# Expert layer in sixteen half-token slots in a skewed order, unrolled, with the norms of the second half and the tail of the first inside it

### What does this kernel compute?

```python
# layer 0: by condition one of three small MLPs, then layer norm
out = where(c == 0, gelu(x @ w1_nr) @ w2_nr, where(c == 1, gelu(x @ w1_tsr) @ w2_tsr,
            gelu(gelu(x @ w1_sr) @ w2_sr) @ w3_sr))          # biases left out here
x = layernorm(x + out) * gamma + beta
# layer 1: layer norm, norm over a sample's tokens, style by subject, 8 experts
h = layernorm(x) * ln_g + ln_b
h = (h - h.mean(1)) * rsqrt(h.var(1) + 1e-08)
h = h * gamma_style[:, None, :] + beta_style[:, None, :]     # from a 4-product chain on the subject
gates, idx = top_k(softmax(h @ router_w), 2); gates /= gates.sum(-1)
hid = relu(einsum('nd,edf->nef', h, exp_w1) + exp_b1)        # 8 experts, 128 -> 512
eout = einsum('nef,efd->ned', hid, exp_w2) + exp_b2          # 512 -> 128
x = x + einsum('ned,ne->nd', eout, combine)
# layer 2: adapter 128 -> 32, expert by domain, 32 -> 128, residual, layer norm
# layer 3: rotation of each group of four features by angles theta and phi
```

### What does the change do?

The eight experts over all tokens become sixteen slots, each of one expert over one half. `SLOTS` gives the order, as (half, expert). Chunks are of 512 tokens, relu and PSUM buffers too; low parts are still made for two chunks at once (a pair). Split weights have six sets instead of two. All engines' expert code is unrolled, and the other stages are put between its steps:

- the norms, router and gates are made for each half separately, those of the second half between pairs 1 and 9 of the experts;
- inverse square roots of three of the four norms move from VectorE's chain of nine operations to one power on GpSimd (in the third norm, for the second half alone);
- the sum over experts is a DMA with accumulation, issued by GpSimd, except in three slots (`DIRECT`);
- the adapter for each sample is chosen before its product with the up weights (8 products instead of 18);
- the first half's adapter and last norm come inside the second half's last slots;
- gates are loaded by slot into a ring of four; small loads go to GpSimd's queue, the weights of layer 0 to ScalarE's, the expert weights are loaded in two parts.

```diff
+SLOTS = ((0, 0), (0, 1), (0, 2), (0, 3), (0, 4), (1, 0), (1, 1), (0, 5),
+         (1, 2), (0, 6), (1, 3), (0, 7), (1, 4), (1, 5), (1, 6), (1, 7))
+NW = 6
+NHID = 3
+NBUF = 4
+NRING = 4
+LAG = 4
+DIRECT = (AT[0, NE - 1], AT[1, NE - 2], AT[1, NE - 1])
+def high(u):
+    return u % 2 == 0 if u < 10 else u % 4 != 3
...
@@ GpSimd
+            def inverse_root(n, g):
+                count[0] += 1
+                pool.wait_ge(var_ready, count[0])
+                V.tensor_tensor(n.inv[:, gs[g]], n.v[:, gs[g]], expo[:], ALU.pow).then_inc(inv_ready, 1)
+            def add_out(s):
+                g, e = SLOTS[s]
+                pool.wait_ge(out_gated, s + 1)
+                if e == 0:
+                    pool.wait_ge(x2T_init, g + 1)
+                else:
+                    pool.wait_ge(out_added[g], 16 * e)
+                pool.dma_start(x2T[g], gated[s % NRING], accum_op=ALU.add).then_inc(out_added[g], 16)
...
@@ ScalarE
+            def relu(n):
+                u = n // 2
+                e = SLOTS[n // FC][1]
+                src, b = bank[HID_BANKS[n % 4]][:], bias_w[:, e, n % FC:n % FC + 1]
+                act.wait_ge(hid_mm, n + 1)
+                if u >= NHID:
+                    act.wait_ge(hid_lo, u - NHID + 1)
+                ins = A_(chunk(hid, n), src, ACT.Relu, bias=b)
+                if high(u):
+                    if u >= NBUF:
+                        act.wait_ge(hid_used, 2 * (u - NBUF) + 2)
+                    ins = A_(chunk(hidh, n), src, ACT.Relu, bias=b)
+                ins.then_inc(hid_f, 1)
...
@@ VectorE
+            def split_hidden(u):
+                dve.wait_ge(hid_f, 2 * u + 2)
+                if u >= NBUF:
+                    dve.wait_ge(hid_used, 2 * (u - NBUF) + 2)
+                if not high(u):
+                    casts[0] += 1
+                    V.tensor_copy(hidh[u % NBUF][:], hid[u % NHID]).then_inc(hid_hi, 1)
+                    dve.wait_ge(hid_hi, casts[0])
+                V.tensor_tensor(hidl[u % NBUF][:], hid[u % NHID], hidh[u % NBUF][:].bitcast(F32),
+                                ALU.subtract).then_inc(hid_lo, 1)
...
+            for u in range(NU):
+                split_hidden(u)
+                if u == 0:
+                    weights_low(1, (1,))
+                    combine(0)
+                if u == 1:
+                    weights_low(2)
+                    root = first_stats(1)
+                    first_rows(1, root)
+                if u == 2:
+                    root = second_stats(1, root)
+                if u == 3:
+                    weights_low(3)
...
+                if u == 4:
+                    gate_out(0)
+                    weights_low(4)
+                if u == 5:
+                    turned_stats(1)
+                    root = variance(n3, 1, TOK_EPS, lng2[:])
+                    gate_out(1)
+                if u == 6:
...
+                    style_factors(1)
+                if u == 7:
+                    gate_out(2)
+                    dve.wait_ge(hs_ready[1], 1)
+                    split_styled(1)
+                if u == 8:
+                    best_logits(1)
+                if u == 9:
+                    gate_out(3)
+                    combine(1)
...
+                if u == 29:
+                    root = last_stats(0)
+                if u >= 11 and u % 2 == 1:
+                    s = (u - 3) // 2
+                    gate_out(s)
+                    if s in DIRECT:
+                        add_direct(s)
+                if u == 30:
+                    dve.wait_ge(rot_done, 16)
+                    last_rows(0, root)
+            gate_out(NS - 1)
+            root = last_stats(1)
+            last_rows(1, root)
...
@@ TensorE
+            spare_products(SPARE_BANK, 14, ident)
...
+            route(0)
+            for n in range(NCH + LAG):
+                if n < NCH:
+                    hidden(n)
+                if n >= LAG:
+                    output(n - LAG)
+                if n == 6:
+                    turn_gates(0)
+                if n == 11:
+                    to_features(1)
+                    pe.wait_ge(combT_ready, 1)
+                    start_sum(1)
+                if n == 17:
+                    route(1)
...
+                if n == 54:
...
+                    adapter_down(0, x2T[0])
+                    pe.wait_ge(combT_ready, 2)
+                    token_rows(0, x2T[0])
+                if n == 58:
+                    adapter_up(0)
...
+            adapter_down(1, last, first=False)
+            token_rows(1, last, first=False)
+            adapter_up(1)
```

More of the change, by code:

```diff
@@ L88, in sem @@
             return ctx.enter_context(nc.semaphore(name))
[L90 to L102, removed]
+        bank = [ctx.enter_context(nc.psum_tensor(f"bank{i}", [P, GT], F32)) for i in range(8)]
+        HID_BANKS = (0, 1, 2, 3)
+        OUT_BANKS = (4, 5)
+        Y_BANKS = ((4, 5), (6, 6))
+        TURN_BANKS = ((5, 3), (6, 6))
+        LOGIT_BANKS = (7, 6)
+        STYLE_BANK = START_BANK = COMB_BANK = 7
+        ADAPT_BANK = DOWN_BANK = 6
+        SUM_BANKS = (7, 4)
+        SPARE_BANK = 2
         xf = sb("xf", [P, NB * T])
@@ new lines, in build, with flat @@
+        hid = [w2m_rows[:, i * 2 * GT:(i + 1) * 2 * GT] for i in range(NHID)]
+        hidh = [sb(f"hidh{i}", [P, 2 * GT], F32R) for i in range(NBUF)]
+        hidl = [sb(f"hidl{i}", [P, 2 * GT], F32R) for i in range(NBUF)]
+        gates01 = xb[:].rearrange("p b t -> p (b t)")
+        gs = [slice(g * G, (g + 1) * G) for g in range(NG)]
+        half = [slice(h * GT, (h + 1) * GT) for h in range(NG)]
+        def flat(t3, g):
+            return t3[:, gs[g], :].rearrange("p b n -> p (b n)")
+        gates = [gates01[:, half[0]], gates01[:, half[1]], flat(cg, 0), flat(cg, 1)]
@@ L291, in build @@
         combT_ready = sem("combT_ready")
+        gates_stored = [sem(f"gates_stored{h}") for h in range(NG)]
+        ld_gates = [sem(f"ld_gates{i}") for i in range(NRING)]
         x2T_mm = sem("x2T_mm")
@@ L303, in build @@
         hid_used = sem("hid_used")
[L304 to L305 removed]
         out_gated = sem("out_gated")
+        out_added = [sem(f"out_added{g}") for g in range(NG)]
+        out_sum = sem("out_sum")
         down_mm = sem("down_mm")
@@ L361, in _ @@
         def _(sp):
-            sp.dma_start(xf[:, 0:GT], x_feat[:, 0:GT]).then_inc(ld_xf0, 16)
-            sp.dma_start(xf[:, GT:], x_feat[:, GT:]).then_inc(ld_xf1, 16)
-            sp.dma_start(wl0[:, 4:9, :], w_l0[:, 4:9, :]).then_inc(ld_wl0b, 16)
+            for g in range(NG):
+                sp.dma_start(xf[:, half[g]], x_feat[:, half[g]]).then_inc(ld_xf[g], 16)
             sp.dma_start(wsm[:], w_small).then_inc(ld_small, 16)
@@ L377, in _ @@
[L377 to L391, removed]
+            sp.dma_start(w1raw[:, 0:2, :], w1[:, 0:2, :]).then_inc(ld_first[0], 16)
+            sp.dma_start(w2raw[:, 0:2, :], w2[:, 0:2, :]).then_inc(ld_first[1], 16)
+            sp.dma_start(w1raw[:, 2:NE, :], w1[:, 2:NE, :]).then_inc(ld_rest[0], 16)
@@ L393, in _ @@
+            for s in range(2, AT[1, 0]):
+                load_gates(s)
+            store_gates(1)
+            for s in range(AT[1, 0], NS):
+                load_gates(s)
+                if s == AT[1, 0] + 3:
+                    spread_rotation()
+            sp.wait_ge(res_ready[0], 1)
+            sp.dma_start(out[:, gs[0], :], res[:, gs[0], :]).then_inc(stored, 16)
             for i in range(2):
@@ new lines, in first_sum, with styled, normed @@
+            def first_sum(g):
+                act.wait_ge(x2T_mm, g + 1)
+                A_(x2T[g], bank[START_BANK][:], ACT.Copy).then_inc(x2T_init, 1)
+            def styled(g, samples, done):
+                act.wait_ge(style_mul, g + 1)
+                for b in samples:
+                    ins = A_(hs[:, b, :], turned_part(b), ACT.Identity,
+                             bias=addT[:, b:b + 1], scale=mulT[:, b:b + 1])
+                ins.then_inc(done, 1)
+            def normed(g):
+                act.wait_ge(nmr_ready, 1)
+                for b in range(g * G, (g + 1) * G):
+                    ins = A_(z[:, b, :], x1[:, b, :], ACT.Identity, bias=nmr[:, b:b + 1], scale=n2.inv[:, b:b + 1])
+                ins.then_inc(z_ready[g], 1)
@@ L550, in _ @@
-            with act.Fori(1, LAST - 1, 2) as e:
-                expert(e, 1)
-                expert(e + 1, 0)
-            act.wait_ge(w_few, NE)
-            for k in range(CL):
-                act.wait_ge(hid_lo, last_slot(k, NHID))
-                relu_last(k)
-            bring_in(ACT.Gelu)
-            for g in range(NG):
-                act.wait_ge(down_mm, g + 1)
-                A_(gT[0:A, g * GT:(g + 1) * GT], bank[DOWN_BANKS[g]][0:A, :], ACT.Gelu,
-                   bias=col(C_DB, A)).then_inc(g_ready, 1)
@@ new lines, in biased, with masked @@
+            def biased(g):
+                dve.wait_ge(ld_xf[g], 16)
+                for b in range(g * G, (g + 1) * G):
```

(254 more changed lines are left out.)

856 lines of the change are left out of this document (345 added, 511 removed).

### What does the profiler show before the change?

The page is one execution under the profiler, slowest core; times in us unless marked ns, Lnnn a source line. Parts: engine busy times, 40 slices in busy tenths (PEclk is TensorE's granted clock), DMA queues, the critical chain, the costliest instruction groups (busy, mean ns, idle before and its releaser), DMA issues.

```text
span 159.3 us, 2203 instructions
## 1 busy us (share of the span) xinstructions
PE 144.1 (90%) x674; PEld 112.5 (71%) x674; DVE 128.6 (81%) x378; ACT 86.5 (54%) x113; POOL 2.5 (2%) x12
## 2 busy tenths in 40 slices
PE   7999899799969999999999999999999999999500
PEld 7444698688948778888888888888888888555400
DVE  3049487999999997699698796996996998928994
ACT  3195389614232666855857677577559576810100
POOL 0000000000400000000000000000000000000000
PEclk9999999857995699999999999999999999999975
DMA  4799800000000730830040030030300300000011
GB/s 136 276 409 440 350 6 0 0 0 0 4 0 5 238 157 18 256 135 1 0 132 0 0 132 0 10 121 0 107 25 0 132 0 0 0 6 0 0 66 66
DMA packets 3816, 12.85 MB, mean 81 GB/s; under 512 B 824, under 2 KB 1232, under 8 KB 3424
## 3 DMA queue, kind: packets, MB, share of 16 engines
q1 hardware_dynamic: 3088, 12.20, 20.5%
q10 hardware_dynamic: 720, 0.55, 1.2%
HBM read 12.18 MB, written 0.57 MB: 80 GB/s over the span
## 4 chain that ended last, share of the span: by engine, by line
PE 75%; DVE 19%; DMA 3%; issue 1%; ACT 0%; DVEq 0%
PE pair L1077 9%; PE pair L1080 9%; PE pair L1078 9%; PE pair L1088 8%; PE pair L1090 8%; PE pair L1089 8%; PE pair L969 5%; DVE n_st L683 3%; PE pair L990 3%; DVE branch L940 3%; DMA wl<-w_l 3%; PE pair L977 2%; DVE n_mv L689 2%; PE pair L1056 2%; PE pair L988 1%; DVE x L823 1%
## 5 line engine op out<-in xcount | busy, mean ns | idle before, releaser
L501 ACT ACTIVATE w2m<-pair,bias 128x1024 f32<-128x1024 f32 x28 | 31.3, 1117 | 25.5 <-PE pair L1080 24.7
L736 DVE TENSOR_TENSOR hidl<-w2m,hidh 128x1024 fp32r<-128x1024 f32 x28 | 34.2, 1223 | 7.8 <-ACT hidh L505 7.3
L1077 PE MATMUL pair<-hsh,w1h 128*128 128x512 f32 x56 | 23.4, 419 | 0.0
L1080 PE MATMUL pair<-hsl,w1h 128*128 128x512 f32 x56 | 23.1, 413 | 0.0
L1078 PE MATMUL pair<-hsh,w1l 128*128 128x512 f32 x56 | 22.8, 407 | 0.0
L1088 PE MATMUL pair<-hidh,w2h 128*128 128x512 f32 x56 | 22.1, 395 | 0.0
L1089 PE MATMUL pair<-hidh,w2l 128*128 128x512 f32 x56 | 22.0, 392 | 0.0
L1090 PE MATMUL pair<-hidl,w2h 128*128 128x512 f32 x56 | 22.0, 392 | 0.0
L505 ACT ACTIVATE hidh<-pair,bias 128x1024 fp32r<-128x1024 f32 x14 | 15.5, 1106 | 0.0
L1080 PEld LDWEIGHTS pair<-hsl,w1h 128*128 128x128 f32 x56 | 11.1, 198 | 3.1 <-DVE hsl L697 0.4
L1078 PEld LDWEIGHTS pair<-hsh,w1l 128*128 128x128 f32 x56 | 11.1, 198 | 2.5
(11 more groups left out here) (177 smaller groups left out, 223.4 us busy)
## 6 DMA issues: line engine op xcount, KB each, us to landing
w1raw<-w SPq DMA_DIRECT2D x1, 2048.0 KB, 11.8
w2raw<-w SPq DMA_DIRECT2D x1, 2048.0 KB, 16.2
rot<-rot_all SPq DMA_DIRECT2D x1, 1536.0 KB, 6.2
hs<-gates_all SPq DMA_DIRECT2D x3, 512.0 KB, 3.4
gates<-gates_all SPq DMA_DIRECT2D x3, 512.0 KB, 3.7
wsm<-w_small SPq DMA_DIRECT2D x1, 730.0 KB, 7.2
xf<-x_feat SPq DMA_DIRECT2D x2, 256.0 KB, 4.2
hs<-gates_all SPq DMA_DIRECT2D x2, 256.0 KB, 3.3
```

The costliest lines, as they stand in the source:

```text
L501: ins = A_(hid[c % NHID], src, ACT.Relu, bias=b)
L736: V.tensor_tensor(hidl[c % NBUF][:], hid[c % NHID], hidh[c % NBUF][:].bitcast(F32), ALU.subtract).then_inc(hid_lo, 1)
L1077: M(o, w1h[par][:, cs], flat(hsh, h), start=True, stop=False)
L1080: ins = M(o, w1h[par][:, cs], flat(hsl, h), start=False, stop=True)
```

### What were the times without the change?

| | |
|---|---|
| median of 3 runs | 161.06 us (160.99 to 161.33) |
| the profiled execution | 161.08 us |
| its span in the profile | 159.3 us |
| PE busy | 144.1 us (90%) |
| DVE busy | 128.6 us (81%) |
| ACT busy | 86.5 us (54%) |
| POOL busy | 2.5 us (2%) |
| mean granted TensorE clock | 0.939 |

### What did the forecast say?

TensorE was taken to set the time between first expert and last output product, 88 us of products in 91 us. 161 - 12 - 10 + 9 + 2 - 3 = 147 us; predicted 146 us, range 140 to 153.

### What happened to the run time?

Run time went up by 3.2%.

The changed kernel is slower: 166.25 us (median of 4, 164.95 to 167.28) against 161.03 us, a ratio of 1.032 (1.024 to 1.039). Measured once more beside other runs of the kernel before it took 164.79 us against 161.71 us, a ratio of 1.018 (1.009 to 1.027): slower both times, by 5.2 us and by 3.1 us. The first four experiments were timed in a set without the changed kernel; their distance to it is taken from 166.25 us, and their ratios to the kernel before stand beside it.

The account below looks back on a forecast made before the run.

Parts of the forecast that it names:

- The start, 12 us saved: Before the first expert product: branch products ready near 18 us, norms over four samples, expert products from about 34 us.
- VectorE overloaded in the head of the expert loop: First ten pairs of chunks: 38 us of VectorE work in 28 us of TensorE, so TensorE waits 8 to 10 us.
- The tail, 22 us cut to 11 or 12, 10 us saved: Behind the last output product: only the second half's gating, adapter and norm are left, 11 to 12 us for 22.
- The end of the loop, 2 us allowed: Expert loop after its head: VectorE and ScalarE each nearly as loaded as TensorE, 2 us added.
- 3 us credited for losses of the old stretch: Expert stretch: of 4 us of its own losses before, most removed by the overlap or repeated; 3 us taken off.
- The rival named, gatings held up by accumulating transfers: Expert loop: gating waits for four DMA transfers on one queue, 1.5 us in 14 of 16 slots, 21 us added; slower 0.02.

Follow-up runs that it names:

- The first four experiments: Changed kernel with second half's norms left out, 160.11 us; pair 10's small work later, 162.36; tail's early products behind last outputs, 161.86; that plus first half's last norm later, 160.18.

### Why was the prediction wrong?

It forecast 146 us, range 140 to 153, and 0.97 for faster; the kernel took 166.25 us and is slower. The main cause of the outcome: side work was put into the in-order queues of VectorE and TensorE ahead of work that TensorE's expert products wait for. These waits, none before, are 8.8 us between 32 and 82 us and 5.1 us between 140 and 148 us. In the profiled execution both places are followed by products at the lower clock. With the same work in another order, 3.2 us of VectorE's moved out of the crowded stretch and the tail's side work moved behind the last outputs, the kernel took 155.6 us, 9.2 us less than the changed one beside it and 4% less than the kernel before.

The sum was 161 - 12 (start) - 10 (tail) + 9 + 2 - 3 (stretch of the expert products) = 147 us. Measured are -14.1, -2.5 and +21.7 us. So the tail is 7.5 us off and the stretch 13.7 us. The stretch divides so, by an estimate from the rows of both timelines:

| us between the first and the last expert product | before | after |
|---|---|---|
| 384 expert products, 0.231 and 0.2325 us apart | 88.7 | 89.3 |
| waits | 0 | 14.7 |
| other products on TensorE, at the full clock | 5.8 | 9.7 |
| added by the lower clock | 3.3 | 3.4 |
| rest | 0.6 | 3.0 |
| stretch | 98.4 | 120.1 |

Point by point:

- **The start, 12 us saved: right.** The first half's norms start at 17.09 us (about 18 forecast) and the first expert product comes at 32.23 us instead of 46.35, 14.1 us earlier.
- **VectorE overloaded in the head of the expert loop (its first ten or eleven pairs of chunks), TensorE waiting 8 to 10 us: right in mechanism and size.** The waits are 8.8 us. VectorE was busy 37.77 of the 40 us from 40 to 80 us. It was checked from two sides: with the second half's norms left out (7.3 us of VectorE) the kernel took 160.1 us, and with 3.2 us of small work moved later 162.4 us. Not all of the 8.8 us is side work: the first wait, 1.2 us at 37 us, comes while VectorE itself has waited 1.4 us for ScalarE's first relus, and 0.6 us is for rows that ScalarE makes.
- **The tail, 22 us cut to 11 or 12, 10 us saved: the term that failed most.** The prediction took a product that starts at 137.37 us for the last output product. Twelve more output products follow it: the kernel before already worked its first half's adapter in between the second half's outputs, and its last output product starts at 144.51 us. The tail was 14.55 us, not 22, and is 12.05 us now: 2.5 us saved. The forecast of the new tail was right, the reading of the old one was wrong.
- **The end of the loop, 2 us allowed for all that comes after the head: too small.** The first half's last norm, rotation and two gatings stand on VectorE among the last low parts, and TensorE's early adapter products wait for VectorE's add of the last but one expert's output, and stand ahead of the last two output chunks. The waits there are 5.1 us, and 0.8 us more at 95 us. With those products alone moved behind the outputs the kernel took 161.9 us; with the norm moved too, 160.2 us.
- **3 us credited for losses of the old stretch that go away: not obtained.** The old stretch had one period at the lower clock (0.55 granted in the mean of 50 to 55 us). The profiled execution of the new one has two, at a granted 0.50 in 80 to 82 us behind a wait of 2.8 us, and again behind the wait of 3.4 us. By the rows, some 8 products at 0.43 us instead of 0.23 in the first and about as much in the second are 3.4 us together, as much as before. The Trainium skill, "TensorE: Matmul & The Clock Gate" (Part 1: The HAM clock gate), says that the throttled state is the default and that activity releases it; this trace agrees, with products at half speed right behind both pauses. But a pause does not always bring it: in a second profiled execution of the same kernel the same wait of 2.8 us was followed by products at 0.23 us (granted clock 1.00 from 80 to 90 us), and that execution took 1.4 us less. What decides it, no run shows.
- **Left out of the sum: the side products on TensorE.** Turns, router and adapter products that stood outside the expert stretch now stand in it: about 9.7 us of them by their rows, where the old stretch had 5.8. No reordering of VectorE gives these 3.9 us back; moving the second half's early adapter products behind the last outputs takes some 2 us of them out of the stretch.
- **The rival named, gatings held up by accumulating transfers: not what happened, though the kernel was slower.** There are 13 such transfers, not 14. They land 3.3 to 4.4 us after issue, and no wait of VectorE for one is shown anywhere in the changed kernel, with four buffers for gated outputs. In the head VectorE's idle time is 2.5 us, 2.0 of it for ScalarE. That the rival's price, 168 us, lies near the measured time is chance. Adding on VectorE instead was not tried.

Why was so high a chance given to "faster"? The sum went by totals for long stretches, and took VectorE's spare time as usable wherever it is. Only the head was compared, engine by engine, with what TensorE needs there; the last six pairs were not.

What stays open: the kernel with both moves still took 155.6 us. Its waits in the head are 6.7 us, and how much of them a better order could remove was not tried. Of the stretch's 120.1 us, 3.0 us are neither products, waits nor clock by this account. Part of it is restarts: behind a wait or a side product the first expert product takes 0.34 us to the next instead of 0.23. No run isolates the rest.

### What carries over to other kernels?

Before side work is put into the loop of the limiting engine, compare for each short stretch, not for the loop, what the feeding engine must do until the next deadline with what the limiting engine has queued. In an in-order queue an item with a late deadline ahead of one with an early deadline can cost its full length (here 3.1 us for 3.2 us of work), and the pause that it makes on TensorE may be followed by products at half speed besides, in some executions and not in others. At the end of a pipeline put what only shortens a later chain behind what the pipeline still needs, and look up the last instruction of the stretch in the timeline before sizing the tail: there may already be an overlap in it.

### What did the runs show of the hardware?

- ScalarE's relus and high parts went from 55.0 to 72.2 us. One of 512 columns is 687 ns and one of 1,024 is 1,117 ns, which is 0.84 ns a column and 257 ns for each instruction. Halving them thus costs 0.13 us each by duration, and 0.07 us by the time from start to start (0.58 and 1.02 us), since neighbours overlap. Ten more high parts of 512 columns were given to ScalarE, 6.8 us. The Trainium skill, "ScalarE: Activation LUTs" (What ACT_TABLE_LOAD costs), gives some 280 ns for each instruction, when its bias is a column operand, beside 0.833 ns a column; the two durations agree with that to within 3%. ScalarE was not what held TensorE for most of its waits here.
- One power over 128x4 elements on GpSimd is 1.08 us in the rows. In the kernel before, the chain of small VectorE operations from 35.28 to 36.87 us took 1.6 us for the eight samples together:

```profile
L422 POOL TENSOR_TENSOR n_inv<-n_v,expo 128x4 f32<-128x4 f32 x7 | 7.5, 1078 | 68.4 <-DVE n_v L680 68.4
```

- The changed kernel's time spreads over 164.65 to 168.08 us in eight executions, and it goes with the mean granted TensorE clock: 0.952 in the two longest (167.28 and 168.08 us), 0.960 and 0.961 in the two of 166.3 and 166.2 us, 0.968 to 0.973 in the four below 165 us. The two profiled ones differ by the period at the lower clock behind the wait at 80 us, which one has (166.22 us) and the other has not (164.78 us).
